# A four-layer network of attentions and expert layers: the last expert layer dispatched in tiles of tokens, and the wide attentions' value product taken per head

## The edit

For layers 0 and 1 the value product becomes one product for each head: 64 columns of weights, 128 columns going through, written to either half of the partitions, and one copy of 128x256 on ScalarE in place of two of 64x256.

The last expert layer no longer applies all experts to all tokens. VectorE and TensorE rank each token within its expert, for the first four tiles of tokens during the end of the attention. GpSimd scatters rows of 258 numbers (the normalized token, the token after attention, its gate and its row of the output) to a table in HBM, sorted by expert. VectorE computes a list of 15 tiles of up to 128 tokens with one expert each; SyncE, TensorE and VectorE load its numbers into registers. Then for each tile: its rows and the first weights are fetched, the rows are transposed, and the hidden product (fp32, without the split), output product, bias, gate and sum follow; GpSimd scatters the rows to the output. The second weights of all experts lie in SBUF, in the room of the wide attentions' weights. The table in HBM is filled with a mark for empty rows during layer 1. The helpers that are left out below are `rank_half` (a prefix sum over the choices with triangular and all-one matrices on TensorE), `list_tiles` (twelve small VectorE operations that write `table`) and constants.

```diff
                     elif kind == "A" and m.wide:
 
                         after(pe, m.use("T", g, b))
-                        for i in range(2):
-                            h = G * g + 2 * i
-                            last = nc.tensor.matmul(bank[:, 2 * i * S:2 * (i + 1) * S], va[j][:, h * 64:(h + 2) * 64],
-                                                    pT[g][:, 2 * i:2 * i + 2, :], start=True, stop=True)
+                        for i in range(G):
+                            h = G * g + i
+                            p_ = slice(64 * (i % 2), 64 * (i % 2) + 64)
+                            last = nc.tensor.matmul(bank[p_, i // 2 * S:(i // 2 + 1) * S], va[j][:, h * 64:(h + 1) * 64],
+                                                    pT[g][:, i, :], start=True, stop=True)
...
                     if kind == "A" and m.wide:
                         bank = read(a, use)
-                        for e in range(2):
-                            p_ = slice(64 * e, 64 * e + 64)
-                            last = nc.scalar.activation(oT[j][p_, 2 * g:2 * g + 2, :],
-                                                        bank[p_, :].rearrange("p (i e t) -> p i e t", i=2, e=2)[:, :, e, :], ACT.Copy)
-                        last.then_inc(taken[use[0]], 1)
+                        nc.scalar.activation(oT[j][:, 2 * g:2 * g + 2, :],
+                                             bank[:, 0:2 * S].rearrange("p (i t) -> p i t", i=2), ACT.Copy)\
+                          .then_inc(taken[use[0]], 1)
...
+            sp.wait_ge(sem("table"), 1)
+            expert = [sp.value_load(table[0:1, TILES + i:TILES + i + 1], min_val=0, max_val=E - 1) for i in range(TILES)]
+            start = [sp.value_load(table[0:1, i:i + 1], min_val=0, max_val=ROWS - 128) for i in range(TILES)]
+
+            def fetch_weights(i):
+                if i >= 4:
+                    after(sp, uses["tile_hidden", i - 4])
+                source = A["L3_experts"][bass.ds(expert[i], 1), :, :].rearrange("a p f -> (a p) f")
+                sp.dma_start(tile_w1[i % 4], source[:, 0:512]).then_inc(sem(f"ld_tile_w1{i % 4}"), 16)
+                sp.dma_start(tile_b1[:, i % 4, :], source[:, 1024:1028]).then_inc(sem(f"ld_tile_w1{i % 4}"), 16)
+
+            def fetch_tokens(i):
+                if i >= 3:
+                    sp.wait_ge(sem("tile_done"), i - 2)
+                sp.dma_start(tile_in[i % 3], sent[bass.ds(start[i], 128), :]).then_inc(sem(f"ld_tile_in{i % 3}"), 16)
+
+            for i in range(4):
+                fetch_weights(i)
+            sp.wait_ge(sem("sent"), 16 * B)
+            for i in range(3):
+                fetch_tokens(i)
+            for i in range(3, TILES):
+                if i + 1 < TILES:
+                    fetch_weights(i + 1)
+                fetch_tokens(i)
+            for k in range(3):
+                sp.wait_ge(sem(f"stored{k}"), 16 * ((TILES - k + 2) // 3))
...
+        def choose(v, c, h):
+
+            half = slice(4 * h, 4 * h + 4)
+            parts = {n: small[n][:, half, :] for n in ("L", "ex", "eq", "one1", "pri")}
+            columns = {n: col[n][:, half] for n in ("m1", "km")}
+
+            def wide(name):
+                return columns[name].unsqueeze(2).to_broadcast([128, 4, E])
+
+            if h == 0:
+                loaded(v, "f3")
+            use = uses["logits", 3, h]
+            logits = read(v, use)[:, 4 * E * h:4 * E * (h + 1)].rearrange("p (t e) -> p t e", t=4)
+            v.tensor_tensor(parts["L"], logits, br[3][:, :].unsqueeze(1).to_broadcast([128, 4, E]), ALU.add)\
+             .then_inc(taken[use[0]], 1)
+            after(v, use)
+            c(v.tensor_reduce(columns["m1"], parts["L"], AX_X, ALU.max))
+            v.tensor_tensor(parts["ex"], parts["L"], wide("m1"), ALU.subtract).then_inc(sem("route_max"), 1)
+            c(v.tensor_tensor(parts["eq"], parts["L"], wide("m1"), ALU.is_equal))
+            c(v.tensor_tensor(parts["eq"], parts["eq"], parts["pri"], ALU.mult))
+            c(v.tensor_reduce(columns["km"], parts["eq"], AX_X, ALU.max))
+            v.tensor_tensor(parts["one1"], parts["eq"], wide("km"), ALU.is_equal).then_inc(sem("chosen3"), 1)
+            v.wait_ge(sem("chosen3"), h + 1)
+            if h == 0:
+                v.tensor_reduce(route3["sum"][:, 0, :], parts["one1"].rearrange("p t e -> p e t"), AX_X, ALU.add)\
+                 .then_inc(sem("summed"), 1)
...
+        def locate(v, c, h):
+
+            half = slice(4 * h, 4 * h + 4)
+            z, rz = col["z"][:, half], col["rz"][:, half]
+            v.wait_ge(sem("route_exp"), 4 + h)
+            c(v.tensor_reduce(z, small["ex"][:, half, :], AX_X, ALU.add))
+            c(v.reciprocal(rz, z))
+            v.tensor_scalar(cargo[:, half, 2 * D], rz, tg[:, 7:8], None, ALU.mult).then_inc(sem("gated"), 1)
+            rank = read(v, uses["rank", 3, h])[:, 0:4 * E].rearrange("p (t e) -> p t e", t=4)
+            pos = route3["pos"][:, half, :]
+            c(v.tensor_tensor(pos, rank, counted["base"][:, :, :].to_broadcast([128, 4, E]), ALU.add))
+            c(v.tensor_tensor(pos, pos, small["one1"][:, half, :], ALU.mult))
+            c(v.tensor_reduce(col["s"][:, half], pos, AX_X, ALU.add))
+            v.tensor_copy(position[:, half], col["s"][:, half]).then_inc(sem("placed"), 1)
...
+        def sparse_tensor(pe):
+            rank_half(pe, 0)
+            turn_tensor(pe, "f3", 1, xn)
+            route_half(pe, 3, 1).then_inc(filled[uses["logits", 3, 1][0]], 1)
+            rank_half(pe, 1)
+            pe.wait_ge(sem("table"), 1)
+            expert = [pe.value_load(table[0:1, TILES + i:TILES + i + 1], min_val=0, max_val=E - 1) for i in range(TILES)]
+
+            def turn(i):
+                use = uses["tile_in", i]
+                bank = fill(pe, use)
+                pe.wait_ge(sem(f"ld_tile_in{i % 3}"), 16 * (i // 3 + 1))
+                nc.tensor.transpose(bank[:, 0:128], tile_in[i % 3][:, 0:D], ident[:, :]).then_inc(filled[use[0]], 1)
+
+            def hidden(i):
+                use = uses["tile_hidden", i]
+                bank = fill(pe, use)
+                pe.wait_ge(sem(f"ld_tile_w1{i % 4}"), 32 * (i // 4 + 1))
+                after(pe, uses["tile_in", i])
+                for nb in range(4):
+                    last = nc.tensor.matmul(bank[:, nb * 128:(nb + 1) * 128], tile_w1[i % 4][:, nb * 128:(nb + 1) * 128],
+                                            tile_xT[i % 2], start=True, stop=True)
+                last.then_inc(filled[use[0]], 1)
+
+            def outputs(i):
+                use = uses["tile_out", i]
+                bank = fill(pe, use)
+                after(pe, uses["tile_hidden", i])
+                for nb in range(4):
+                    block = tile_w2[:, bass.ds(expert[i], 1), nb * D:(nb + 1) * D].rearrange("p a d -> p (a d)")
+                    last = nc.tensor.matmul(bank[:, 0:D], tile_hidden[i % 2][:, nb, :], block, start=nb == 0, stop=nb == 3)
+                last.then_inc(filled[use[0]], 1)
+
+            pe.wait_ge(sem("ld_tile_w2"), 16)
+            turn(0)
+            turn(1)
+            hidden(0)
+            for i in range(TILES):
+                if i + 2 < TILES:
+                    turn(i + 2)
+                if i + 1 < TILES:
+                    hidden(i + 1)
+                outputs(i)
...
+        def sparse_scalar(a):
+            for h in range(2):
+                half = small["ex"][:, 4 * h:4 * h + 4, :]
+                if h:
+                    turn_scalar(a, "f3", 1, xnT)
+                a.wait_ge(sem("route_max"), 4 + h)
+                nc.scalar.activation(half, half, ACT.Exp).then_inc(sem("route_exp"), 1)
+
+            def turn(i):
+                use = uses["tile_in", i]
+                bank = read(a, use)
+                nc.scalar.activation(tile_xT[i % 2], bank[:, 0:128], ACT.Identity, bias=lng[:, 1:2], scale=lng[:, 0:1])\
+                  .then_inc(taken[use[0]], 1)
+
+            def hidden(i):
+                use = uses["tile_hidden", i]
+                bank = read(a, use)
+                if i >= 2:
+                    read(a, uses["tile_out", i - 2])
+                for nb in range(4):
+                    last = nc.scalar.activation(tile_hidden[i % 2][:, nb, :], bank[:, nb * 128:(nb + 1) * 128], ACT.Relu,
+                                                bias=tile_b1[:, i % 4, nb:nb + 1])
+                last.then_inc(taken[use[0]], 1)
+
+            loaded(a, "f3")
+            turn(0)
+            turn(1)
+            for i in range(TILES):
+                hidden(i)
+                if i + 2 < TILES:
+                    turn(i + 2)
...
+        def sparse_vector(v, c):
+            choose(v, c, 1)
+            locate(v, c, 1)
+            list_tiles(v, c)
+            expert = [v.value_load(table[0:1, TILES + i:TILES + i + 1], min_val=0, max_val=E - 1) for i in range(TILES)]
+            v.wait_ge(sem("ld_tile_b2"), 16)
+            for i in range(TILES):
+                use = uses["tile_out", i]
```

(152 more changed lines are left out.)

85 lines of the change are left out of this document (42 added, 43 removed).

## The computation

```python
x = x + jnp.tanh(g_xattn[3]) * _L3_xattn_ref(_layernorm(x, axis=-1), ctx_1024, ctx_1024, mask_BxS2_if1, ...)
x = x + jnp.tanh(g_ffn[3]) * _L3_ffn_ref(_layernorm(x, axis=-1), ...)

def _L3_ffn_ref(x, Wr, br, ln_g, ln_b, W1, b1, W2, b2):
    xt = x.reshape(-1, 128)                                   # 1024 tokens; hidden width 512, E = 8
    router_probs = jax.nn.softmax(xt @ Wr + br, axis=-1)
    gates = jnp.max(router_probs, axis=-1, keepdims=True)
    idx = jnp.argmax(router_probs, axis=-1)
    xn = layernorm(xt) * ln_g + ln_b
    h = jax.nn.relu(xn @ W1[idx] + b1[idx])                   # per token, of its own expert
    y = (h @ W2[idx] + b2[idx]) * gates
```

## The kernel as it stood

| what | value |
|---|---|
| median of three runs | 800.23 us (796.8 to 800.85) |
| the profiled execution | 798.24 us, its span 796.1 us |
| TensorE (PE) busy | 713.6 us, 90% of the span |
| VectorE (DVE) / ScalarE (ACT) / GpSimd (POOL) busy | 422.0 / 348.0 / 162.8 us |
| output product of the expert layers, L1156 | 180.5 us busy |
| their gated multiply-add on VectorE, 128x128, L1325 | 344 ns each |
| copies of the value product on ScalarE, 64x256, L903 | 48.1 us busy, 376 ns each |
| chain that ended last | PE 73%, DVE 14%, ACT 7%, issue 3% |

### Profiler output for the unedited kernel

The page is one execution under the profiler, slowest core; times in us unless marked ns, Lnnn a source line. Parts: engine busy times, 40 slices in busy tenths (PEclk is TensorE's granted clock), DMA queues, the critical chain, the costliest instruction groups (busy, mean ns, idle before and its releaser), DMA issues.

```text
span 796.1 us, 14333 instructions
## 1 busy us (share of the span) xinstructions
PE 713.6 (90%) x4844; PEld 619.0 (78%) x4844; DVE 422.0 (53%) x1301; ACT 348.0 (44%) x876; POOL 162.8 (20%) x194
## 2 busy tenths in 40 slices
PE   5999999889799999769998889999867887799998
PEld 5899998669688888558986779999845554699997
DVE  4877777736766567854355631212457678211112
ACT  1344444530155555434420144443367786344432
POOL 6333333100200000221202131211032144212110
PEclk9999999989999999988996579999979898699999
DMA  7600000031000000001100000110000000001100
GB/s 250 178 1 2 1 0 1 0 106 34 14 1 1 2 0 0 1 1 27 40 8 14 0 1 27 53 41 26 1 0 1 1 13 2 0 27 53 49 18 27
DMA packets 22339, 20.38 MB, mean 26 GB/s; under 512 B 7572, under 2 KB 17045, under 8 KB 22293
## 3 DMA queue, kind: packets, MB, share of 16 engines
q1 hardware_dynamic: 20821, 17.69, 7.4%
q10 hardware_dynamic: 1472, 2.10, 0.9%
HBM read 19.25 MB, written 0.52 MB: 25 GB/s over the span
## 4 chain that ended last, share of the span: by engine, by line
PE 73%; DVE 14%; ACT 7%; issue 3%; POOL 1%; DMA 1%; SPq 0%; DVEq 0%; POOLq 0%; ACTq 0%
PE bank L1156 21%; PE bank L637 9%; PE bank L698 5%; PE bank L1136 5%; PE bank L648 5%; PE bank L1137 5%; PE bank L1138 5%; PE bank L692 4%; PE bank L684 3%; PE bank L628 3%; ACT pr L884 3%; DVE xn L457 2%; DVE pr L786 2%; DVE stats L435 2%; PE bank L578 1%
## 5 line engine op out<-in xcount | busy, mean ns | idle before, releaser
L1156 PEld LDWEIGHTS bank<-we,hT 128*128 128x128 f32 x1536 | 180.1, 193 | 4.5 <-DMA we<-in_L_experts 0.7
L1156 PE MATMUL bank<-we,hT 128*128 128x128 f32 x1536 | 180.5, 276 | 0.5 <-DMA we<-in_L_experts 0.5
L1325 DVE SCALAR_TENSOR_TENSOR x<-bank,r_cb,x 128x128 f32<-128x128 f32 x256 | 72.1, 344 | 204.6 <-PE bank L1156 204.4
L1227 ACT ACTIVATE hT<-bank,we 128x512 f32<-128x512 f32 x160 | 107.8, 688 | 133.6 <-PE bank L1138 133.5
L450 POOL TENSOR_TENSOR rstd<-ve,exponent 128x1 f32<-128x1 f32 (+1 forms) x56 | 34.6, 617 | 300.9 <-DVE ve L440 300.9
L897 ACT ACTIVATE pT<-bank 77x512 f32<-77x512 f32 x96 | 56.4, 588 | 62.6 <-PE bank L692 62.2
L692 PE MATMUL bank<-ident,pr 128*77 128x128 f32 x384 | 61.4, 285 | 13.7 <-DVE pr L786 13.6
L1136 PE MATMUL bank<-tokens_high,w_high 128*128 128x512 f32 x160 | 69.5, 434 | 1.6 <-issue 1.6
L692 PEld LDWEIGHTS bank<-ident,pr 128*77 128x77 f32 x384 | 47.0, 154 | 30.2 <-issue 20.6
L698 PE MATMUL bank<-pT,va 77*128 77x256 f32 x256 | 67.1, 384 | 0.7 <-ACT oT L903 0.6
L1137 PE MATMUL bank<-tokens_low,w_high 128*128 128x512 f32 x160 | 65.5, 410 | 0.0
(11 more groups left out here) (196 smaller groups left out, 1165.4 us busy)
## 6 DMA issues: line engine op xcount, KB each, us to landing
we<-in_L_experts SPq DMA_DIRECT2D x32, 256.0 KB, 2.7
we<-in_L_experts SPq DMA_DIRECT2D x24, 128.0 KB, 2.1
x<-in_x SPq DMA_DIRECT2D x2, 256.0 KB, 3.1
L0q<-in_L_xattn_Wq SPq DMA_DIRECT2D x1, 512.0 KB, 6.2
L0qs<-in_L_xattn_Wq_swapped SPq DMA_DIRECT2D x1, 512.0 KB, 6.9
L0k<-in_L_xattn_Wk SPq DMA_DIRECT2D x1, 512.0 KB, 7.2
L0ks<-in_L_xattn_Wk_swapped SPq DMA_DIRECT2D x1, 512.0 KB, 7.6
L0v<-in_L_xattn_Wv SPq DMA_DIRECT2D x1, 512.0 KB, 8.2
```

What stands on the lines that cost most here:

```text
L1156: last = nc.tensor.matmul(bank[:, t * D:(t + 1) * D], h[:, nb, t * S:(t + 1) * S], we[n][j][:, offset + nb * D:offset + (nb + 1) * D], sta ...
L1227: nc.scalar.activation(hT[q % 2][:, nb, :], bank[:, :], func, bias=we[n][j][:, at:at + 1])\
L1325: last = v.scalar_tensor_tensor(x[:, tile, :], bank[:, t * D:(t + 1) * D], s3["cb"][:, tile, bass.ds(2 * i + j, 1)], x[:, tile, :], ALU.mu ...
```

## A guess before measuring

TensorE was taken to bound the two wide attentions, and a serial loop of fetch, turn and products the dispatched last expert layer. The terms summed as 800 - 20 - 0 = 780 us, range 760 to 799.

## Timing with the edit

Slower: a run takes 0.8% more time than it did.

The median went from 799.65 us (20 runs, 796.78 to 801.34) to 805.44 us (20 runs, 800.08 to 810.65). The ratio is 1.008, with a 95% interval of 1.0062 to 1.0098: slower by 0.8%, where 780 us was forecast.

What follows compares the result with a forecast made beforehand.

Steps and rivals of the forecast that it cites:

- no change in the last expert layer: Last expert layer: dense products of about 110 us replaced by tiles ending near 796 us, so a gain of 0.
- The loop: Last expert layer: fetch, turn, hidden and output products, VectorE in series; period 5.5 to 7.5 us, taken 6.4, twelve 77 us.
- The start of the tiles: Last expert layer: ranking, eight scatters, tile table and register loads run from logits at 680.94 to first output about 711.
- The attentions: Two wide attentions: value product from 1.07 to about 0.55 us, some 0.4 for each of 64 groups, 26 us, 20 reaching the path.
- products on separate output columns overlap: Narrow attention: eight records of 32-column weights fit in 0.42 us, taken as overlap; basis for 0.55 us in the wide attentions.
- comes close behind: Wide attentions: VectorE, busy 14.81 of 20 us, is near TensorE's limit, so 20 of the 26 us reach the path.
- The end: Last expert layer, after the twelve periods: two tiles and a scatter, 8 us, ending near 796.
- strongest way to slower: Half clock throughout (13 more), scatters and register loads dearer (10 more), only 12 us from attention: 811 us; slower given 0.11.
- three separate misfortunes: The parts of the 811 us case: half clock throughout, dearer scatters and register loads, only 12 us from attention.

## Review

### Why the prediction was wrong

The forecast was 780 us: 800, less 20 for the attentions, with no change in the last expert layer. It came out at 805.4. Both terms failed: the attentions gave 8.6 us and not 20, and the dispatched layer cost about 15 us and not 0. The second is why the kernel became slower. The main cause is that the dispatched layer is a serial path, longer than the dense products it replaces: from the second logits of the choice of experts to the end of the span it takes 798.5 - 666.6 = 131.9 us, where the dense layer took 796.1 - 680.9 = 115.2. Two stretches make it so. Twelve tile periods of 6.9 us (82.9 us) go one after another, since TensorE waits for rows whose fetch waits for TensorE's own last output. And 17.2 us pass ahead of the first fetch while SyncE loads 30 registers one by one. With the turn of a tile (the transpose of its rows) moved behind the output product, one move in TensorE's order, the kernel took 766.5 us. With the register loads spread over the tiles instead, it took 788.6, and with both 749.1: the layer then takes 76.1 us, and the kernel is 41 us under the one that has the change of the attentions alone (790.2). The dispatch is sound; its order was not.

- **The loop: right in mechanism, mis-sized by 5.9 us.** The forecast named the closed loop and bounded a period by 5.5 us at full clock and 7.5 at half. The trace has 5.33 in the first period, at a granted clock of 1.00, and 7.2 in the last four, at 0.50. The forecast took 6.4, between the two, so 77 us; the trace has 6.9 in the mean and 82.9, at a mean granted clock of 0.65. With products that nothing reads put into the waits, the clock stayed at 1.00, the period was 5.29 us and the time 782.6: the low clock alone is worth about 12 x 1.6 = 19 us. The low clock comes with the loop: once the wait is gone, it is 0.96 without such products. The Trainium skill ("TensorE: Matmul & The Clock Gate", Part 1) says that the default state is throttled and that activity releases it. The traces agree: 0.50 with TensorE idle from 680 to 700 us, 1.00 with the waits filled.
- **The start of the tiles: mis-sized by 10.4 us.** The forecast allowed 30 us from the second logits (680.9) to the first output (711). It was 40.4 (666.6 to 707.1). The step that failed is the register loads: it named them but gave them no price of their own, and no row of the kernel before had one. They took 0.57 us each on SyncE. Loaded one tile ahead, they brought the first output to 26.3 us behind the second logits (668.6 to 694.9) and gave back 16.8 us by the medians. The Trainium skill ("DMA: Bandwidth & Descriptors", Latency and other measured facts) gives a floor of about 600 ns for a `tensor_load`; this trace is near that for a whole load with its register arithmetic (0.57 us), not for the load's own record (0.27 us).
- **The attentions: mis-sized by 11.4 us.** The forecast took 0.4 us from each of 64 groups, 26 us, and let 20 through. (Its own figures, 1.07 less 0.55, make 0.52; and 1.07 us is a group's length to its modelled end, where from start to start it is 0.87 to 0.91.) The value product alone on the kernel before gave 790.2 against 798.75 us: 8.6. The step that failed was to price the product by itself, from 32-column products of another layer. It did shorten, from 0.87 to 0.59 us from start to start. But the products on either side each grew by 0.10, and weights are no longer loaded ahead where full and half width meet, so a group of layer 0 keeps 0.08. Its reason for the shorter product, that products on separate output columns overlap, is not borne out: with the heads in another order, two in a row on the same columns, the kernel took 789.5 us against 790.2. That VectorE "comes close behind" was not the reason in layer 0, where TensorE is still busy 20.00 of 20 us; it holds at the end of layer 1, where TensorE waits up to 2.35 us for VectorE and the last three tiles gain only 0.3 us. The single copy on ScalarE, which the forecast did not price, took a wait of 0.42 us from the steady steps of layer 1. The Trainium skill ("TensorEngine Tiling (Array Packing)", Key Properties) says that changing the tiling mode drains TensorE; the late weight loads would fit that, but no run here separates it.
- **The end: right.** Two more tiles and a scatter were priced at 8 us; the trace has 8.3 (790.24 to 798.5).

The terms add up: 780 + 11.4 + 10.4 + 5.9 = 807.7, near the 805.4 measured. The forecast had named a strongest way to slower, 811 us: half clock throughout, dear register loads, little from the attentions. It is the case that came, with somewhat less of the low clock. It had been given as three separate misfortunes, when the low clock and the register loads both come from one design, a serial path.

### What to carry to other kernels

When dense work is replaced by little work in a pipeline, count the loop and not the work: write down which transfer waits for which output in each engine's order, and keep any instruction that waits for a transfer behind the work that releases the next one. Here one moved call was worth 39 us. Register loads cost like small operations in series (0.57 us each here), so load what the first fetch needs and the rest behind it. And price an edit of a product together with its neighbours, at a place where TensorE has no gap.

### What the runs showed of the hardware that was not expected

- A group of products with 64 weight columns between products of 128 lengthened the product on either side by 0.10 us from start to start; the weight loads at both changes of width began only with their product (92.49 and 93.08 in the kernel with the value product alone). The order of the two column halves made no difference (789.5 against 790.2 us).
- Adding 22 TensorE records to each tile period shortened the kernel by 22.8 us, 19.9 of them in the dispatched layer, where the granted clock was 1.00 in place of 0.65.
- A DMA issue from registers takes 0.52 us on SyncE from start to start (694.14 to 698.28 for eight), and an indirect scatter of 128 rows 0.96 us on GpSimd. A fill of 8.4 MB in HBM during layer 1 landed in 38.6 us; the step of that layer that ran under it was as long as the next (14.51 and 14.52 us), but the next issue on SyncE has a record of 24.59 us (from 214.15), and what held it is not shown.
